# Digits of the indices in one transfer, another order of the constants and selectors, nine dummy matmuls

## What was changed

The digits come in one transfer that repeats the 32 rows four times, first in SP's queue; the indices go from SP's queue to ACT's. The shift and the mask of each partition are computed out of bit 5 of the lane number (three VectorE operations for eight memsets). The operations for `one_less` stand partly behind the digits. The selectors of the fields are made in four parts (fields 0-1, 2-3, 4-9, 10-17) and not in two (0-3, 4-17), and TensorE waits for each part ahead of the first distance that reads it. Nine dummy matmuls run, where fourteen did.

```diff
@@ -34,11 +34,12 @@
 GROUP = 2
 GROUPS = [(a, a + GROUP) for a in range(0, PICKED, GROUP)]
 LOOKUPS = 4
-WARM = 14
+WARM = 9
 GATHERED = [len([f for f in range(SLOTS * j, SLOTS * j + WIDTH[j]) if f >= PICKED]) for j in range(BLOCKS)]
 TR, TT = 125, 8
 TR_WIDE = 112
 FIRST_FIELDS = 4
+SELECTED = [(0, 2), (2, 4), (4, 10), (10, PICKED)]
 TMAX = 4
 AWAKE = 12
 PER_STEP = {1: 4, 2: 2, 3: 1, 4: 1}
@@ -246,6 +247,7 @@
         bits = 3 * TT // 2 * BT * PICKED
         slot_bit = flat(gate_all[:, 1:3, :])[:, 0:bits].bitcast(i32).rearrange("p (l t b f) -> p l t b f", l=3, t=TT // 2, b=BT)
 
+        odd = sb("odd", [P, 1], i32)
         shift = sb("shift", [P, 1], i32)
         keep = sb("keep", [P, 1], i32)
         coef = sb("coef", [P, P], bf16)
@@ -374,9 +376,7 @@
 
         @block.sync
         def _(sp):
-            sp.dma_start(index[:, :, :], x_in.rearrange("(t p) f -> p t f", p=P)).then_inc(index_in, 16)
-            for g in range(2):
-                sp.dma_start(x_raw[DIGITS * g:DIGITS * (g + 1), :], xt_in).then_inc(x_in_sem, 16)
+            sp.dma_start(x_raw[:, :], xt_in.unsqueeze(0).to_broadcast([P // DIGITS, DIGITS, BATCH])).then_inc(x_in_sem, 16)
 
             rows_of = emb_in[0:PICKED * ROWS_PER_FIELD, :].rearrange("(f p t) e -> p f (t e)", f=PICKED, t=TT)
             for q, (a, b) in enumerate([(0, FIRST_FIELDS), (FIRST_FIELDS, PICKED)]):
@@ -599,8 +599,7 @@
                     act.activation(gate_t[:, 2, :], gate_ps0[0:FIELDS, :], ACT.Relu, bias=sen_b[:, 1:2]).then_inc(gate_ready, 1)
 
 
-            for g in range(2, P // DIGITS):
-                act.dma_start(x_raw[DIGITS * g:DIGITS * (g + 1), :], xt_in).then_inc(x_in_sem, 16)
+            act.dma_start(index[:, :, :], x_in.rearrange("(t p) f -> p t f", p=P)).then_inc(index_in, 16)
             act.wait_ge(eps_made, 1)
             act.activation(unused[:, :], eps[:, :], ACT.Sqrt)
 
@@ -727,10 +726,6 @@
             dve.memset(ident[:, :], 0.0).then_inc(ident_made, 1)
             dve.memset(eps[:, :], EPS).then_inc(eps_made, 1)
 
-            for digit, most, few in ((shift, 7, 3), (keep, 7, 15)):
-                for g in range(P // DIGITS):
-                    dve.memset(digit[DIGITS * g:DIGITS * (g + 1), :], (most, few)[g % 2]).then_inc(digits_made, 1)
-
             prepared = [0]
 
             def then(ins):
@@ -744,31 +739,36 @@
                                   own[:, a:b].unsqueeze(2).to_broadcast([P, b - a, P]), ALU.mult).then_inc(select_ready, 1)
 
             dve.wait_ge(lane_made, 1)
-            dve.tensor_scalar(lane_digit[:, 0:1], lane[:, :], 4, None, ALU.logical_shift_right)
-            then(dve.tensor_scalar(lane_digit[:, 1:2], lane[:, :], 15, None, ALU.bitwise_and))
-            then(dve.tensor_tensor(lane_square[:, :], lane_digit[:, :], lane_digit[:, :], ALU.mult))
-            then(dve.tensor_tensor(lane_sum[:, :], lane_square[:, 0:1], lane_square[:, 1:2], ALU.add))
-            dve.tensor_scalar(one_less[:, :], lane_sum[:, :], -1.0, 1.0, ALU.mult, ALU.add).then_inc(one_less_ready, 1)
+            then(dve.tensor_scalar(odd[:, :], lane[:, :], 5, 1, ALU.logical_shift_right, ALU.bitwise_and))
+            dve.tensor_scalar(shift[:, :], odd[:, :], -4.0, 7.0, ALU.mult, ALU.add).then_inc(digits_made, 1)
+            dve.tensor_scalar(keep[:, :], odd[:, :], 8.0, 7.0, ALU.mult, ALU.add).then_inc(digits_made, 1)
             dve.wait_ge(apart_made, 1)
             then(dve.tensor_scalar(apart_low[:, :], apart[:, :], DIGITS - 1, None, ALU.bitwise_and))
             then(dve.tensor_scalar(own[:, :], apart_low[:, :], 0.0, None, ALU.is_equal))
             dve.wait_ge(coef_made, 2)
             dve.tensor_copy(coef[DIGITS:2 * DIGITS, :], coef_low[DIGITS:2 * DIGITS, :])
             then(dve.memset(coef[P // 2:P, :], 1.0))
-            selectors(0, FIRST_FIELDS)
-
-            dve.wait_ge(digits_made, 2 * (P // DIGITS))
-            dve.wait_ge(x_in_sem, 16 * (P // DIGITS))
+            selectors(*SELECTED[0])
+            dve.tensor_scalar(lane_digit[:, 0:1], lane[:, :], 4, None, ALU.logical_shift_right)
+            then(dve.tensor_scalar(lane_digit[:, 1:2], lane[:, :], 15, None, ALU.bitwise_and))
+
+            dve.wait_ge(digits_made, 2)
+            dve.wait_ge(x_in_sem, 16)
             dve.tensor_scalar(x_digit[:, :], x_raw[:, :], shift[:, 0:1], keep[:, 0:1], ALU.logical_shift_right,
                               ALU.bitwise_and).then_inc(digit_ready, 1)
             dve.wait_ge(digit_ready, 1)
             dve.tensor_tensor(x_rows[P // 2:P, :], x_digit[P // 2:P, :], x_digit[P // 2:P, :], ALU.mult).then_inc(x_rows_ready, 1)
+            then(dve.tensor_tensor(lane_square[:, :], lane_digit[:, :], lane_digit[:, :], ALU.mult))
+            then(dve.tensor_tensor(lane_sum[:, :], lane_square[:, 0:1], lane_square[:, 1:2], ALU.add))
+            dve.tensor_scalar(one_less[:, :], lane_sum[:, :], -1.0, 1.0, ALU.mult, ALU.add).then_inc(one_less_ready, 1)
+            selectors(*SELECTED[1])
+            selectors(*SELECTED[2])
             dve.wait_ge(index_in, 16)
             for bit in range(3):
                 last = dve.tensor_scalar(slot_bit[:, bit, :, :, :], index[:, :, 0:PICKED].unsqueeze(1).to_broadcast([P, TT // 2, BT, PICKED]),
                                          1 << bit, None, ALU.bitwise_and)
             then(last)
-            selectors(FIRST_FIELDS, PICKED)
+            selectors(*SELECTED[3])
 
             def projections():
 
@@ -1061,8 +1061,8 @@
                     pe.wait_ge(table_in[0], 32)
                 if f == FIRST_FIELDS:
                     pe.wait_ge(table_in[1], 32)
-                if f + 2 == FIRST_FIELDS:
-                    pe.wait_ge(select_ready, 2)
+                if f + 2 in [a for a, _ in SELECTED]:
+                    pe.wait_ge(select_ready, [a for a, _ in SELECTED].index(f + 2) + 1)
                 if f + 2 < PICKED:
                     distance(f + 2)
                 look_up(f)
```

## The computation

```python
xe = emb[x + OFFSETS[None, :]]                 # 512 x 39 x 16
z = jnp.max(xe, axis=2)
a = relu(relu(z @ sen_w1.T + sen_b1) @ sen_w2.T + sen_b2)
x_sen = a[:, :, None] * xe
def _bilinear_all(v, W):
    proj = jnp.einsum('bfe,de->bfd', v, W)
    p = proj[:, I_IDX] * v[:, J_IDX]           # all pairs i < j
    return p.reshape(v.shape[0], -1)
h = concatenate([_bilinear_all(xe, Wb1), _bilinear_all(x_sen, Wb2)], axis=1)   # 512 x 23712
for w, b, g, be in layers:                     # 23712 -> 400 -> 400 -> 400
    h = relu(_bn(h @ w.T + b, g, be))
return h @ mw3.T + mb3
```

## Where the time went without the edit

| what | value |
|---|---|
| time, median of 3 (lowest to highest) | 499.16 us (498.67 to 499.79) |
| the profiled execution's own time | 498.98 us |
| its span | 497.2 us |
| TensorE matmul busy | 481.9 us (97%) |
| VectorE busy | 349.9 us (70%) |
| ScalarE busy | 214.1 us (43%) |
| GpSimd busy | 118.9 us (24%) |
| mean granted TensorE clock | 0.993 |
| chain that ended last, TensorE's share | 85% |

### One profiled run, no edit

The page is one execution under the profiler, slowest core; times in us unless marked ns, Lnnn a source line. Parts: engine busy times, 40 slices in busy tenths (PEclk is TensorE's granted clock), DMA queues, the critical chain, the costliest instruction groups (busy, mean ns, idle before and its releaser), DMA issues.

```text
span 497.2 us, 6630 instructions
## 1 busy us (share of the span) xinstructions
PE 481.9 (97%) x2612; PEld 456.4 (92%) x2612; DVE 349.9 (70%) x324; ACT 214.1 (43%) x203; POOL 118.9 (24%) x102
## 2 busy tenths in 40 slices
PE   7999779999999999999999999999999999999997
PEld 5889679999999999999999999999999999999762
DVE  6778395857777966758649786768778785772565
ACT  5854334324444453344444533453334524250564
POOL 7787788887810000000000000000000000000230
PEclk9999889999999999999999999999999999999999
DMA  8378967344487545235899695234874652310000
GB/s 203 89 237 245 305 218 243 86 158 134 132 256 227 176 161 160 95 131 189 280 308 317 237 288 162 95 118 141 240 207 132 204 167 87 119 57 1 0 2 0
DMA packets 36186, 82.12 MB, mean 165 GB/s; under 512 B 6034, under 2 KB 9628, under 8 KB 36061
## 3 DMA queue, kind: packets, MB, share of 16 engines
q1 hardware_dynamic: 29729, 74.07, 47.1%
q10 hardware_dynamic: 3744, 7.01, 4.0%
q0 software_dynamic: 2688, 0.69, 1.3%
HBM read 70.68 MB, written 6.88 MB: 156 GB/s over the span
## 4 chain that ended last, share of the span: by engine, by line
PE 85%; DVE 5%; SPq 4%; ACT 2%; DMA 2%; issue 1%; ACTq 0%; DVEq 0%
PE looked L1079 13%; PE looked L1080 12%; PE looked L1081 12%; PE distance L1079 12%; PE distance L1081 12%; PE distance L1080 12%; PE looked L1047 2%; DMA opC<-blocks 2%; PE looked L1165 1%; DVE stats L951 1%; PE looked L1010 1%; DVE feat_lo L930 1%; SPq L466 1%; SPq L467 1%; SPq L498 1%
## 5 line engine op out<-in xcount | busy, mean ns | idle before, releaser
L927 DVE TENSOR_TENSOR w_lo<-w_raw,w_hi 128x1600 fp32r<-128x1600 f32 (+2 forms) x49 | 80.7, 1646 | 94.7 <-ACT w_hi L687 94.7
L1079 PE MATMUL looked<-w_hi,feat_hi 128*128 128x400 f32 (+1 forms) x364 | 128.6, 353 | 7.9 <-DVE feat_lo L930 4.5
L687 ACT ACTIVATE w_hi<-w_raw 128x1600 fp32r<-128x1600 f32 (+2 forms) x48 | 67.0, 1395 | 158.3 <-PE distance L1081 147.7
L1080 PE MATMUL looked<-w_lo,feat_hi 128*128 128x400 f32 (+1 forms) x364 | 126.1, 346 | 0.0
L1081 PE MATMUL looked<-w_hi,feat_lo 128*128 128x400 f32 (+1 forms) x364 | 126.0, 346 | 0.0
L1079 PE MATMUL distance<-w_hi,feat_hi 128*128 128x400 f32 (+1 forms) x364 | 125.3, 344 | 0.0
L1081 PE MATMUL distance<-w_hi,feat_lo 128*128 128x400 f32 (+1 forms) x364 | 125.2, 344 | 0.0
L1080 PE MATMUL distance<-w_lo,feat_hi 128*128 128x400 f32 (+1 forms) x364 | 124.8, 343 | 0.0
L553 POOL DMA_INDIRECT rows_b<-in_emb,table_row x84 | 109.1, 1299 | 25.6 <-issue 25.3
L930 DVE TENSOR_TENSOR feat_lo<-feat,feat_hi 128x2048 fp32r<-128x2048 f32 (+2 forms) x49 | 101.1, 2064 | 1.4 <-ACT feat_hi L689 1.1
L561 POOL TENSOR_TENSOR feat_lo<-feat,feat_hi 100x512 fp32r<-100x512 f32 x6 | 7.8, 1292 | 337.5 <-ACT feat L718 337.5
(11 more groups left out here) (147 smaller groups left out, 301.2 us busy)
## 6 DMA issues: line engine op xcount, KB each, us to landing
w_raw<-in_w SPq DMA_DIRECT2D x30, 800.0 KB, 4.5
w_raw<-in_w SPq DMA_DIRECT2D x20, 600.0 KB, 3.8
opB<-blocks SPq DMA_DIRECT2D x30, 256.0 KB, 4.5
opC<-blocks SPq DMA_DIRECT2D x7, 768.0 KB, 7.3
opB<-blocks SPq DMA_DIRECT2D x9, 512.0 KB, 6.1
blocks<-emb_t ACTq DMA_DIRECT2D x7, 512.0 KB, 6.3
opB<-blocks SPq DMA_DIRECT2D x2, 1024.0 KB, 9.8
blocks<-proj_t ACTq DMA_DIRECT2D x7, 256.0 KB, 5.3
```

Of the source, the lines that this page charges most:

```text
L687: act.activation(w_hi[0:R, s, 0:T, :], w_raw[0:R, s, 0:T, :], ACT.Copy).then_inc(w_hi_ready, 1)
L927: dve.tensor_tensor(w_lo[0:R, s, 0:T, :], w_raw[0:R, s, 0:T, :], w_hi[0:R, s, 0:T, :].bitcast(fp32), ALU.subtract).then_inc(w_lo_ready, 1)
L1079: pe.matmul(out, hi, w_hi[0:R, s, q, :], start=start, stop=False)
L1080: pe.matmul(out, hi, w_lo[0:R, s, q, :], start=False, stop=False)
```

## Forecast, written ahead of the run

TensorE was taken to bound the kernel for most of its length, so a gain at the head should reach the end. The gain, capped by w_raw, gave 499.16 - 0.9 = 498.3 us, range 497.3 to 499.4 us.

## Timing with the edit

Change in run time: +1.1%.

| kernel | median us (lowest to highest) | against the kernel before, ratio (95% interval) |
|---|---|---|
| before | 499.18 (498.67 to 499.79) | |
| after | 504.45 (502.66 to 505.84) | 1.0107 (1.0091 to 1.0123) |

The change makes the kernel 5.3 us slower. The profiled execution of the changed kernel took 505.84 us, the longest of its six, with a span of 504.0 us (497.2 before). Each median is of six executions.

The account below looks back on a forecast made before the run.

Parts of the forecast that it names:

- The digits would be there at 3.9 us: Head: the digits as one transfer at the head of SP's queue, estimated at 3.9 us instead of 4.8.
- the strongest case against: Head: nine dummies end near 4.4 us, TensorE idles 0.9 us, clock falls, costing 1.25 us: 499.5 us; slower 0.10.
- A shift of turn(0, 0), the first turning of looked-up embeddings on TensorE, reaches the end whole: From turn(0, 0) to the end: nothing on the path has a fixed time, so its gain should reach the end.
- VectorE is ready in time, and the later selectors are made ahead of their fields: Head: VectorE should be ready by the digits' 3.9 us; later selectors are made ahead of their fields.
- the 0.65 us of the prediction: VectorE: the selectors of later fields were to cost about 0.65 us more in all.
- w_raw caps the gain near 0.9 us: Ahead of turn(0, 0): VectorE's conversions wait for w_raw, estimated to land 0.8 us earlier, capping the gain near 0.9 us.

## Afterwards

### Why the prediction was wrong

The prediction was 498.3 us (range 497.3 to 499.4), a gain of 0.9 us; measured were 504.45 us against 499.18 us. The step that failed is the time of the digits' one transfer.

**The main cause.** The digits' one transfer is slow because its source is written as four repeats of 32 rows: with 4 as its slowest (outer) dimension, on average 3.3 of its 128 packets are under way at once, where the four separate transfers of before had 7.7. VectorE starts on the digits at 7.71 us instead of 4.87 us. These 2.84 us, and 2.5 us more of first lookups at the lower clock that followed, are what the stage behind them lost (5.25 us). The kernel before with only the transfers of the digits and the indices changed took 504.36 us beside 500.42 us for the kernel before, a loss of 0.58 to 1.11%, where the whole change lost 0.91 to 1.23%. The changed kernel with the same bytes laid out in device memory as 128 rows in one piece, in the same place of the queue, read them at 3.65 us and took 498.42 us beside the same 500.42 us. With four separate copies and an unused row behind each, so that no byte is read twice and the outer dimension stays 4, they were read at 7.54 us and the kernel took 504.82 us: it is the shape, not the rereading.

The Trainium skill states a rule that says this ("DMA: Bandwidth & Descriptors", section "Why a DMA increments its semaphore by 16 and not by 1"): for a DMA issued from SP or ACT, the slowest dimension over 1 of source and target is looked at, and the DMA runs on the largest number of engines up to 16 that divides both. For 4 repeats onto 128 partitions that is 4 engines. The runs agree as far as they show it (the trace names no engine): on average 3.3 to 4.0 packets were under way in the four kernels with an outer dimension of 4, 6.1 with the digits in 8 groups of rows, 8.6 in 16 groups and 12.5 with 128 rows in one piece. That 16 groups are not as fast as 128 rows (read at 4.83 us and 3.65 us) is not in the rule.

Point by point:

- **The digits would be there at 3.9 us: wrong, and the step that failed.** The estimate scaled the time of the indices' transfer, read at 3.47 us in the kernel before, by bytes and place in the queue, as if each transfer were spread alike. The digits were read at 7.71 us. The 3.65 us with 128 rows in one piece show that bytes and place had been sized about right; the shape of the source had been put at nothing.
- **The clock would fall only in the strongest case against, for 1.25 us: wrong in size, and it happened.** It was priced with digits on time, nine dummies that end near 4.4 us and a gap of 0.9 us. The nine dummies ended at 5.22 us, because none of them reached the higher pace that the last seven of the fourteen had in the kernel before, and TensorE then waited 3.90 us for the digits. The granted clock was 0.58 and 0.56 of full from 8 to 12 and from 12 to 16 us, and the stretch of the first three lookups took 7.31 us instead of 4.80 us. The late digits suffice for this: with fourteen dummies and the same transfers the first distance still came at 9.11 us, the clock was 0.56 from 8 to 12 us, and the time was 504.36 us. What nine dummies instead of fourteen cost by themselves stays open. With 24 dummies in the changed kernel it took 502.75 us (ratio 1.0050 for 1.0107), but its one profile does not show where that was gained.
- **A shift of turn(0, 0), the first turning of looked-up embeddings on TensorE, reaches the end whole: right, to 1.6 us.** In the profiles of eight kernels with the digits read between 3.65 and 8.19 us, turn(0, 0) moved between 18.47 and 24.32 us, and the time from it to the end of the span stayed within 478.1 to 479.7 us.
- **VectorE is ready in time, and the later selectors are made ahead of their fields: right.** In the changed kernel it sat idle for 4.52 us before the digits, with the digits in one piece still for 0.47 us, and no wait of TensorE names a selector. In four parts the selectors cost 3.02 us of VectorE for 2.83 us in two, 0.2 us more and not the 0.65 us of the prediction.
- **w_raw caps the gain near 0.9 us: the mechanism right, the size somewhat off.** With the digits in one piece the first distance came 1.02 us earlier (5.27 us for 6.29 us), but VectorE waited 1.08 us for w_raw until 12.27 us, 0.45 us earlier than before where 0.8 had been estimated, and turn(0, 0) came 0.60 us earlier. The time of that kernel is lower by 0.16 to 0.58% (ratio 0.9942 to 0.9984): a gain of the forecast size exists, but not with this transfer. By the medians it is 2.0 us, of which the 0.60 us at turn(0, 0) explain a part; the rest is open. That its 498.42 us lie so near the predicted 498.3 us is luck, since the kernel before took 500.42 us beside it and not 499.16 us.

### What to carry to other kernels

Merging transfers keeps the bytes and can lose the spread: look at the outer dimension of both sides of the merged transfer before counting on the issue time that it saves, since four repeats of 32 rows moved with 3.3 packets at once and 128 rows in one piece with 12.5. On a path that starts everything else, one late transfer can also let TensorE's clock fall, and here the slow lookups behind it (2.5 us) cost nearly as much again as the lateness itself (2.84 us). An operand that is the same in several partition groups was read sooner when it lay whole in device memory (3.65 us) or came in one transfer a group (4.87 us) than when it was written as a repeat in the source (7.71 us); what it costs to lay it out ahead of the kernel is in none of these times.

### What the runs showed of the hardware

- A source of three dimensions that do not merge cost something beyond its outer dimension: with 16 groups of 8 rows SP's issue took 0.68 us (0.41 us for 128 rows in one piece), the first packet started 0.49 us later, and from the last packet's end to VectorE's start it was 1.07 us against 0.57 us. With 8 and 4 groups it was 1.00 and 1.02 us. The cause was not isolated.
- A transfer with a small outer dimension also held back the queue behind it: the four table transfers took SP 5.68 us to issue in the changed kernel, 3.55 us behind the digits in 8 groups, 2.92 us behind 16 groups and 2.61 us behind one piece, and w_raw's issue began at 7.27 us in the changed kernel and at 3.86 us behind one piece. While the digits were moved, the table's packets of 512 bytes already ran between them, from 2.66 us on; how much of the digits' 4.28 us (2.27 to 6.55 us) that cost was not separated.
- TensorE's full pace can come late as well as be lost, and the granted clock of the windows does not show it in the head: with the digits in 16 groups, read as early as before (4.83 us for 4.87 us), the first eight lookup matmuls took 1.92 us in the profiled execution, against 1.05 us before in the same view, though both windows from 4 to 12 us list a clock of 1.00. The kernel was slower by 0.12 to 0.58%.
